# A graph layer's block sums in five loads of 512 runs, with a ring of eight for the sums

**Profile.** One profiled execution on the slowest core, in us unless ns is written; L12 is line 12 of the kernel. 1 busy time (PEld: TensorE's weight loads), 2 busy tenths in 40 slices (PEclk: granted clock), 3 DMA queues, 4 the chain that ended last, 5 costly groups with the idle time before them and its releaser, 6 DMA issues.

```text
span 5578.2 us, 83918 instructions
## 1 busy us (share of the span) xinstructions
PE 3974.2 (71%) x17464; PEld 2314.7 (41%) x17464; DVE 2352.8 (42%) x8236; ACT 754.9 (14%) x1681; POOL 2946.3 (53%) x3119
## 2 busy tenths in 40 slices
PE   4667677677776776776777776677677767776677
PEld 3334344444444443443444444344344434444344
DVE  5334434344444444344444444344344444434444
ACT  3111111111111111111111111111111111111111
POOL 5654555554555555554555554455555555555554
PEclk7567767776777767666767767677776776768678
DMA  7343444343434344444343444343444344343444
GB/s 226 107 102 95 103 99 107 101 103 98 104 100 103 102 102 100 103 103 102 100 109 97 104 103 101 96 107 100 103 102 106 101 105 104 104 107 97 110 103 113
DMA packets 827774, 589.86 MB, mean 106 GB/s; under 512 B 535130, under 2 KB 748654, under 8 KB 826878
## 3 DMA queue, kind: packets, MB, share of 16 engines
q1 hardware_dynamic: 660752, 317.60, 22.0%
q0 software_dynamic: 149520, 255.42, 18.7%
q10 hardware_dynamic: 16990, 11.41, 0.8%
HBM read 429.06 MB, written 155.04 MB: 105 GB/s over the span
## 4 chain that ended last, share of the span: by engine, by line
issue 22%; SPq 20%; another core or an unknown queue 18%; PE 16%; DVE 12%; ACTq 9%; DMA 1%; ACT 1%; DVEq 0%
SPq L930 14%; ACTq L1038 7%; DVE R L1116 5%; PE bank L1199 5%; PE bank L682 4%; PE bank L1212 3%; DVE R L1113 2%; SPq L927 2%; PE bank L1189 2%; DVE E L1100 2%; ACTq L1035 2%; PE bank L725 2%; SPq L646 1%; SPq L738 1%
## 5 line engine op out<-in xcount | busy, mean ns | idle before, releaser
L867 POOL DMA_INDIRECT R<-l_table,src x3031 | 2864.3, 945 | 2529.1 <-DVE R L1116 1749.2
L1199 PE MATMUL bank<-w,hs 100*128 100x192 f32 x6446 | 1715.2, 420 | 445.0 <-DVE R L1116 368.3
L1199 PEld LDWEIGHTS bank<-w,hs 100*128 100x128 f32 x6446 | 1434.6, 251 | 886.4 <-issue 788.6
L1113 DVE TENSOR_TENSOR R<-bank,R 128x256 f32<-128x256 f32 x1558 | 650.0, 417 | 2022.4 <-remote 1402.2
L1212 PE MATMUL bank<-R 128*32 128x320 f32 x6448 | 810.7, 583 | 593.8 <-DVE R L1116 480.0
L1116 DVE TENSOR_TENSOR R<-bank,R 128x192 f32<-128x192 f32 x3116 | 951.1, 346 | 0.0
L979 ACT ACTIVATE hs<-bank 100x512 f32<-100x512 f32 x806 | 438.6, 594 | 3352.6 <-issue 1259.3
L1100 DVE COPY E<-bank 128x320 f32<-128x320 f32 x806 | 392.0, 486 | 752.2 <-remote 423.7
L1189 PE MATMUL bank<-ea,w1s 10*100 10x512 f32 x1612 | 619.7, 854 | 2.7 <-DMA ea<-in_ea_p 1.2
L682 PE MATMUL bank<-ZD 128*128 128x450 f32 x776 | 468.8, 767 | 200.7 <-issue 164.7
L1212 PEld LDWEIGHTS bank<-R 128*32 128x32 f32 x6448 | 156.6, 124 | 861.3 <-issue 465.2
(11 more groups left out here) (114 smaller groups left out, 943.1 us busy)
## 6 DMA issues: line engine op xcount, KB each, us to landing
s_tiles<-E SPq DMA_DIRECT2D x395, 320.0 KB
lone_act<-l_table ACTq DMA_DIRECT2D x7168, 0.6 KB
psc<-l_table SPq DMA_DIRECT2D x3584, 0.6 KB
H<-l_table SPq DMA_DIRECT2D x3072, 0.6 KB
R<-l_table,src POOLq DMA_INDIRECT x3031
ea<-in_ea_p SPq DMA_DIRECT2D x202, 224.0 KB
ZD<-s_tiles SPq DMA_DIRECT2D x97, 384.0 KB
ZD<-s_tiles SPq DMA_DIRECT2D x97, 324.0 KB
```

Of the source, the lines that this page charges most:

```text
L867: PL.indirect_dma_start(out=Y[:, g % NB, t, :], out_offset=None, in_=T, in_offset=bass.IndirectOffsetOnAxis(ap=src[:, k:k + 1], axis=0),). ...
L1113: V.tensor_tensor(p[:, :, :, 0:64], w[:, :, 0:128].rearrange("p t (s c) -> p t s c", s=2), y[:, :, 0:64].unsqueeze(2).to_broadcast([128, n ...
L1199: m = PE.matmul(b[:, o * 192:(o + 1) * 192], hs[:, g % 4, t * 128:(t + 1) * 128], w2[:, :], start=True, stop=True, skip_group_check=True)
```

**Timings so far.**

| what | before |
|---|---|
| time, median of 3 | 5588.81 us |
| profiled execution: time / span | 5582.05 us / 5578.2 us |
| busy PE / DVE / POOL / ACT | 3974.2 / 2352.8 / 2946.3 / 754.9 us |
| granted clock of PE, mean | 0.714 |
| DMA packets, bytes | 827774, 589.86 MB |
| of them under 512 B | 535130 |
| chain of waits: issue / SP's queue / another queue | 22% / 20% / 18% |

**Reference program.**

```python
h = jnp.maximum(_layernorm(x, axis=-1), 0.0)
si0, si1 = _fctp_scalar_attr(x0, x1, a, W_si0, W_si1)
l0, l1 = _fctp_scalar_attr(x0, x1, a, W_l1_0, W_l1_1)
h = jax.nn.relu(edge_length_embedded @ W_fc1 / sqrt(10)) * RELU_GAIN
w0, w1, w2, w3 = split(h @ W_fc2 / sqrt(100))              # 64, 64, 32, 32
y0 = l0[edge_src]; y1 = l1[edge_src]
m0 = w0 * y0 * e0                                          # 64
m1 = (w1 * y0)[:, :, None] * e1[:, None, :]                # 64 x 3
m2 = (w2 * e0)[:, :, None] * y1                            # 32 x 3
m3 = w3 * einsum('eud,ed->eu', y1, e1) / sqrt(3)           # 32
s0, s1, s2, s3 = (segment_sum(m, edge_dst) / 4 for m in (m0, m1, m2, m3))
o0 = (s0 @ W_l2_00 + s3 @ W_l2_10) * a / sqrt(96)
o1 = (s1 x W_l2_01 + s2 x W_l2_11) * a / sqrt(96)
out = x + concat(si0 + 0.5 * o0, si1 + 0.5 * o1)
```

**Patch.** A row of s_tiles has the four factors side by side. A block now loads five contiguous runs of each row (160, 96, 128, 64 and 32 numbers, 480 in all), and the weights pw are laid out to match; before, three loads took nine runs of each row (450 numbers in all). E has eight slots. SP gets 14 row groups. The table ea of edge attributes is loaded for eight groups at once. The tables bas, dsti and src are loaded later in the first stage. To make room, statistics of the first stage lie in E's upper slots, and the row groups share eight semaphores per queue.

```diff
-NROW = 13
+NROW = 14
...
-SLOT = 150
+PARTS = ((0, 0, 0, 160), (160, 480, 160, 96), (256, 800, 320, 128), (384, 1120, 480, 64), (448, 1248, 608, 32))
...
+        E = sb("E", [128, 8, 2 * C])
+        late = E[:, 4:8, :].rearrange("p b c -> p (b c)")
+        st = late[:, 0:6 * NT].rearrange("p (j k) -> p j k", k=6)
...
-        E = sb("E", [128, 4, 2 * C])
-        ZP = 3 * SLOT
...
+            if q == min(12, NQ - 1):
                 AC.dma_start(bas[:, :, :], a["bases"].rearrange("o (g t) -> o g t", t=G).to_broadcast([128, NG, G])
-                             ).then_inc(s_b, 16)
+                             ).then_inc(s_d, 16)
+            if q == min(14, NQ - 1):
                 AC.dma_start(dsti[:, :, :], a["dst_t"].rearrange("p (g t) -> p g t", t=G)).then_inc(s_d, 16)
-            if q == min(14, NQ - 1):
+            if q == min(18, NQ - 1):
                 AC.dma_start(src[:, :], a["src_t"]).then_inc(s_i, 16)
...
-            if q >= 11:
+            for _ in range(0 if q < 15 else 1 if q % 2 else 2):
                 next(pieces, None)
...
-        def pieces_of(z, o, n):
-
-            def rows(at, step, width):
-                return bass.AP(tensor=B.tensor, offset=o + at, ap=[[8 * C, n], [step, 3], [1, width]])
-
-            return ((z[:, :, 96:SLOT], rows(0, 53, SLOT - 96)), (z[:, :, 0:64], rows(3 * C, 2 * C, 64)),
-                    (z[:, :, 64:96], rows(3 * C + 64, 2 * C + 32, 32)))
...
-            z = Z[:, j % 2, :, :].rearrange("p n (k c) -> p (n k) c", c=SLOT)
-            for to, of in pieces_of(z, r0 * 8 * C, 128 * NCH):
-                SP.dma_start(to, of).then_inc(s_z[j % 2], 16)
+            every = B[r0 * 8 * C:(r0 + 128 * NCH) * 8 * C].rearrange("(p c x) -> p c x", p=128, x=8 * C)
+            for to, of, _, n in PARTS:
+                SP.dma_start(Z[:, j % 2, :, to:to + n], every[:, :, of:of + n]).then_inc(s_z[j % 2], 16)
...
-            PE.wait_ge(s_z[j % 2], 48 * (j // 2 + 1))
+            PE.wait_ge(s_z[j % 2], 16 * len(PARTS) * (j // 2 + 1))
...
-                if 4 * q >= NG:
+                if 8 * q >= NG:
                     return
                 if q >= 2:
-                    SP.wait_ge(s_h, 2 * q - 2)
-                SP.dma_start(ea[:, q % 2, :], a["ea_p"][q, :, :]).then_inc(s_ea[q % 2], 16)
+                    SP.wait_ge(s_h, 4 * q - 4)
+                SP.dma_start(ea[:, q % 2, :, :], a["ea_p"][:, 2 * q:2 * q + 2, :]).then_inc(s_ea[q % 2], 16)
...
-                if g % 4 == 1:
-                    load_ea(g // 4 + 2)
+                if g % 8 == 5:
+                    load_ea(g // 8 + 2)
...
-                if g >= 4:
-                    k = stores(g - 3) - 1
+                if g >= 8:
+                    k = stores(g - 7) - 1
                     V.wait_ge(s_out[k % 2], 16 * (k // 2 + 1))
-                V.tensor_copy(E[:, g % 4, :], bank[5 + g % 2][:, 0:2 * C]).then_inc(s_e, 1)
+                V.tensor_copy(E[:, g % 8, :], bank[5 + g % 2][:, 0:2 * C]).then_inc(s_e, 1)
```

More of the change, by code:

```diff
@@ L107, in build @@
     EPS = 1e-5
-    ZW = C + 3 * SLOT
+    ZP = 480
+    ZW = C + ZP
     LAST = -(-n_edges // 128) - (NG - 1) * G
@@ L161, in build @@
         psc = sb("psc", [128, 5, C])
-        st = sb("st", [128, NT, 6])
-        mv = sb("mv", [128, NT, 2])
+        E = sb("E", [128, 8, 2 * C])
+        late = E[:, 4:8, :].rearrange("p b c -> p (b c)")
+        st = late[:, 0:6 * NT].rearrange("p (j k) -> p j k", k=6)
+        mv = late[:, 6 * NT:8 * NT].rearrange("p (j k) -> p j k", k=2)
+        tq = late[:, 8 * NT:11 * NT].rearrange("p (k j) -> p k j", k=3)
         nm = sb("nm", [128, NT])
@@ L167, in build @@
         ar = sb("ar", [128, NT])
-        tq = sb("tq", [128, 3, NT])
         H = sb("H", [128, 2, 4 * C])
@@ L186, in build @@
         bas = R[:, NG * G:2 * NG * G].bitcast(i32).rearrange("p (g t) -> p g t", t=G)
-        ea = sb("ea", [112, 2, GE])
+        ea = sb("ea", [112, 2, 2, GE])
         e4 = sb("e4", [128, 2, EC, G, 4])
         hs = sb("hs", [100, 4, GE])
-        E = sb("E", [128, 4, 2 * C])
-        ZP = 3 * SLOT
         NZ = 2 * NCH * ZP
@@ L480, in test @@
         def test():
-            V.wait_ge(s_b, 48)
+            V.wait_ge(s_b, 32)
             V.tensor_tensor(gap[:, 0, :], bound[:, 0, :], bound[:, 1, :], ALU.subtract)
@@ L486, in test @@
             yield
-            V.wait_ge(s_d, 16)
+            V.wait_ge(s_d, 32)
             for q in range(NCUT):
@@ L611, in turned @@
             return zt[:, q, :]
-        def pieces_of(z, o, n):
-            def rows(at, step, width):
-                return bass.AP(tensor=B.tensor, offset=o + at, ap=[[8 * C, n], [step, 3], [1, width]])
-            return ((z[:, :, 96:SLOT], rows(0, 53, SLOT - 96)), (z[:, :, 0:64], rows(3 * C, 2 * C, 64)),
-                    (z[:, :, 64:96], rows(3 * C + 64, 2 * C + 32, 32)))
         def load_chunk(e, c, part):
             o = ((ends[L] - SPAN) * WIN + 128 * c) * 8 * C
-            z = Z[:, L % 2, c, :].rearrange("p (k c) -> p k c", c=SLOT)
-            to, of = pieces_of(z, o, 128)[part]
-            e.dma_start(to, of).then_inc(s_zc[c], 16)
+            to, of, _, n = PARTS[part]
+            e.dma_start(Z[:, L % 2, c, to:to + n],
+                        B[o:o + 128 * 8 * C].rearrange("(p x) -> p x", x=8 * C)[:, of:of + n]).then_inc(s_zc[c], 16)
         def place_chunk(c):
-            PE.wait_ge(s_zc[c], 48)
+            PE.wait_ge(s_zc[c], 16 * len(PARTS))
             if c == 0:
@@ L643, in load_tiles @@
             r0 = (ends[j] - SPAN if ends[j] > SPAN else 0) * WIN
-            z = Z[:, j % 2, :, :].rearrange("p n (k c) -> p (n k) c", c=SLOT)
-            for to, of in pieces_of(z, r0 * 8 * C, 128 * NCH):
-                SP.dma_start(to, of).then_inc(s_z[j % 2], 16)
+            every = B[r0 * 8 * C:(r0 + 128 * NCH) * 8 * C].rearrange("(p c x) -> p c x", p=128, x=8 * C)
+            for to, of, _, n in PARTS:
+                SP.dma_start(Z[:, j % 2, :, to:to + n], every[:, :, of:of + n]).then_inc(s_z[j % 2], 16)
         def load_nodes(j):
-            z = zz[:, j % 2, :]
-            r = A[j * 128:(j + 1) * 128, :, :]
+            r = A[j * 128:(j + 1) * 128, :, :].rearrange("n k c -> n (k c)")
             if j >= 2:
                 SP.wait_ge(s_t5, j - 1)
[L653 to L658, removed]
+            for to, _, of, n in PARTS:
+                SP.dma_start(zz[:, j % 2, C + to:C + to + n], r[:, of:of + n]).then_inc(s_z[j % 2], 16)
         def places(j, i):
@@ L775, in last_pair @@
                 AC.wait_ge(s_out[b], 16 * ((NSP // 2 + NG - NSP - b + 1) // 2))
-            load_chunk(AC, NCH - 1, 2)
-            load_chunk(SP, NCH - 1, 0)
-            load_chunk(SP, NCH - 1, 1)
+            for part in (0, 4):
+                load_chunk(AC, NCH - 1, part)
+            for part in (1, 2, 3):
+                load_chunk(SP, NCH - 1, part)
             norm(L)
@@ L827, in build @@
             s_rp = sem("s_rp")
-            s_rw = [sem(f"s_rw{i}") for i in range(len(ROW))]
-            s_rwa = [sem(f"s_rwa{i}") for i in range(len(ROWA))]
+            s_rw = [sem(f"s_rw{i}") for i in range(8)]
+            s_rwa = [sem(f"s_rwa{i}") for i in range(8)]
             lone = [psc[:, :, :].rearrange("p q c -> p (q c)")[:, 0:G * C].rearrange("p (t c) -> p t c", t=G),
@@ L903, in store @@
                 SP.dma_start(B[h * 128 * 2 * C:(g + 1) * 128 * 2 * C].rearrange("(q p c) -> p q c", q=n, c=2 * C),
-                             E[:, h % 4:h % 4 + n, :]).then_inc(s_out[k % 2], 16)
+                             E[:, h % 8:h % 8 + n, :]).then_inc(s_out[k % 2], 16)
             def load_raw(r):
@@ L929, in row @@
                 v = bass.RuntimeValue.of_register_unchecked(held_sp[n % RB]).with_bounds(min_val=0, max_val=(NP - 1) * 4 * C)
-                SP.dma_start(lone[i % 2][p:p + 1, t, :].bitcast(u8), TB[:, bass.ds(v, 4 * C)]).then_inc(s_rw[i], 16)
+                SP.dma_start(lone[i % 2][p:p + 1, t, :].bitcast(u8), TB[:, bass.ds(v, 4 * C)]).then_inc(s_rw[i % 8], 16)
                 SP.free_register(held_sp[n % RB])
@@ L967, in build @@
                         stored(g)
-                        for part in range(3):
+                        for part in range(len(PARTS)):
                             load_chunk(SP, c, part)
@@ L1037, in act_row @@
                 v = bass.RuntimeValue.of_register_unchecked(held[n % RA]).with_bounds(min_val=0, max_val=(NP - 1) * 4 * C)
-                AC.dma_start(lone_act[p:p + 1, i % 2, t, :].bitcast(u8), TB[:, bass.ds(v, 4 * C)]).then_inc(s_rwa[i], 16)
+                AC.dma_start(lone_act[p:p + 1, i % 2, t, :].bitcast(u8), TB[:, bass.ds(v, 4 * C)]).then_inc(s_rwa[i % 8], 16)
                 AC.free_register(held[n % RA])
@@ L1162, in build @@
                     elif g in row_of:
-                        V.wait_ge(s_rw[row_of[g]], 16 * GE)
+                        V.wait_ge(s_rw[row_of[g] % 8], 16 * GE * (row_of[g] // 8 + 1))
                     elif g in rowa_of:
```

(47 more changed lines are left out.)

**After the run.** Change in run time: +2.9%.

The changed kernel took 5762.0 us (median of 10 runs, 5746.89 to 5782.51) against 5596.6 us before (10 runs), a ratio of 1.029 with a 95% interval of 1.0268 to 1.0312: 165 us slower.

A forecast was written before the change was run, and what follows sets the result against it. No engine was taken as the limit by itself: PE, DVE and POOL took turns waiting. Ring 175 + loads 50 - columns 31 - row group 20 = 174 us less, giving 5415 us, range 5250 to 5580.

The forecast's parts named there:

- No engine is the limit by itself.: Main loop: PE busy 71% of the span; PE, DVE and POOL take turns waiting for data and buffers.
- The 14th row group: SP's queue and POOL: 512 more issues of some 0.26 us, 133 us, and 5 us off POOL; charged 20 us.
- The ring of eight: DVE's copy into E: eight slots take nearly all 589 us of waits away; 30%, about 175 us, reaches the end.
- The loads: Loads of Z: 199 thousand fewer packets, estimated at 185 us of the DMA engines; about 50 us reach the end.
- the columns: PE's placement: 480 columns for 450 add 31 us to 468.8 us, nearly all on the path.
- The prediction's own strongest rival: SP is the limit, E's waits move to gathers; five issues, more rows, 30 columns make it 5640 us; slower: 0.07.

**Why the prediction was wrong.**

The prediction was 5415 us, faster; the kernel took 5762.0 us. The main cause of the outcome is that SP's queue was already full, and that the change gave it a 14th group of 512 rows to issue. In the kernel before, that edit alone took 5603.1 us to 5731.1 (+128 us); in the changed kernel, undoing it alone gave 5621.5 us for 5762.0 (141 us less). The second cause is the ring of eight: with four slots of it in use the changed kernel took 5678.6 us (83 us less). The rest of the change is a gain: with 13 row groups and four slots of the ring in use the kernel stood at 0.9912 of the kernel before, interval 0.988 to 0.9945. The steps are: 5603.1 us before, +128 for the group to 5731.1, -53 for loads, columns and tables to 5678.6, +83 for the ring to 5762.0. The first three times stand side by side; the last comes from runs beside which the kernel before took 5596.6 us, and by the ratios to the kernel before the group is worth 147 us and the ring 93 us in the changed kernel.

Point by point:

- **"No engine is the limit by itself."** This is the first step that failed. It went by the engines' busy shares (PE 71%), in which SP's queue is not counted, and by that queue's 14% of one chain. In the kernel before SP's semaphore instructions took 163 us of the 5367 us after the first stage, at most 286 us with the gaps in which a wait can hide; the rest it spent issuing, 4465 us of it on rows. The wait list of SP was nearly empty, and that meant a full queue, not an idle one. With one row group less on ACT, and none less on SP, the changed kernel took 5667 us against 5699 us for its repeat, with overlapping intervals, where the kernel before, run beside each, took 5531 and 5532 us; one row group less on SP was worth 141 us. So it is SP's queue and not row issues in general.

- **The 14th row group, charged with 20 us.** It costs 128 us in the kernel before and 141 in the changed one. The issue time was taken as 0.26 us a row, 133 us in all and near the bare price of 0.33 us; the error was to let only 20 of the 133 us reach the end. The mean price, 0.66 us, would have been wrong too: it would make 337 us. A row costs about 0.33 us once POOL has stood still for 2 us and 1.3 us late in a stretch of gathers; with nearly all the gathers left out of the kernel it cost 0.337 us on average. POOL's time in stretches of gathers (gathers less than 0.6 us apart taken together, from 210 us on) was 3575 to 3605 us in every kernel with all its gathers, which fits that the rows of an added group are issued in added time of POOL standing still: 512 x 0.33 is 169 us, an estimate from these numbers. Measured were 128 us for the step from 13 to 14 groups in the kernel before, and 169 and 141 us for the steps from 12 to 13 and from 13 to 14 in the changed one. The Trainium skill (DMA: Bandwidth & Descriptors, section "Issuing engines are not separate DMA queues") says that spreading DMAs over engines saves only the time to initiate them, "usually small relative to the DMA itself". Here it is not small: a packet of 640 bytes took a DMA engine 32 ns (median), and SP 596 ns to issue, so that 7168 rows with their index loads took 4718.6 us of SP's queue.

- **The ring of eight, credited with 175 us.** It costs 83 us with 14 groups, and 1.0028 against 0.9912 with 13, some 65 us. The prediction took all 589 us of idle time ahead of the copy into E as waits that eight slots would remove. They removed only those named as waits for stores: after the change these 165 us were gone, and the unnamed ones had grown by 149 us. And a buffer doesn't make a full queue faster. That the longer ring costs time is shown; why it does is open. With it DVE no longer waits 249 us for stores, PE's idle time ahead of the placements' matmuls grows from 201.8 to 413.4 us, and these matmuls themselves take 505.7 us for 475.6. Placing a block one group later cut that idle time by 71 us only (394.0 to 322.7), did not shorten the matmuls, and brought 19 us with overlapping intervals, too little to decide. SP's rows took 4718.6 us with eight slots and 4618.5 us with four, and POOL's gathers lie in 491 stretches of 7.31 us on average with eight and in 531 of 6.76 us with four, where a row issued late in a stretch is the dearest. But with 13 row groups, where the ring costs some 65 us, the stretches are alike (493 of 7.31 us, 492 of 7.32 us), so their length is not the whole of it. POOL's standing pauses of over 8 us grew from 257 to 471 us with the ring; the later placement cut them from 447 to 289 us for those same 19 us.

- **The loads, credited with 50 us, and the columns, charged with 31.** The mechanism held in its first part: fewer packets and less of the DMA engines' time. PE's placement matmuls went from 468.8 to 505.7 us, 37 us more, but with four slots in use they took 475.6 us, so most of the 37 is not the columns. The shortest placement matmul took 538 ns before and 566 after, the longest 1121 and 1170; over 776 of them 28 to 49 ns are 22 to 38 us, an estimate that has the 31 us in it. The net gain of all that is left of the change was 53 us (5731.1 to 5678.6), where the prediction had 19; no run has the loads alone, so how much of it is theirs is open. Five issues for three cost SP only 23 us more (309.0 against 286.0), and this part also has what the prediction did not count: half as many loads of ea (52 us less of SP's queue) and stores of out that took SP 48 us less.

- **The prediction's own strongest rival** had SP as the real limit and 5640 us. Its main mechanism was right and its price too small; the five loads and 30 columns, which it counted as losses, belong to the part that gained 53 us.

**What to carry to other kernels.**

Add up the sequencer time of every queue that issues many small DMAs, from start to start, before calling a kernel balanced: a queue that hardly waits can be the limit though no page counts it as busy, and a run with less work on it tells. More buffer behind such a queue doesn't make it faster; here the stop moved to PE, which takes its work in order, and the kernel lost 83 us. Price an added issue by what it costs at the margin, here 0.25 to 0.33 us where the mean was 0.66, and ask what the issues compete with.

**What the hardware showed that was not expected.**

POOL's indirect gathers slow down the issues of another engine's queue. SP's row issue with its move took 0.337 us from start to start without gathers and 0.596 us with them, and even the register moves between the issues, 29 ns as a rule, took up to 1.4 us. The cost grows with the time since a stretch of gathers began, from 0.455 us a row in its first 2 us to 1.308 us from 5 to 10 us. What it is that SP waits for there isn't shown by any run, nor whether the gathers' issue or their transfers do it.

With nearly all gathers left out PE was granted 0.89 of its clock in the main loop, against 0.71 in the changed kernel. First the run without gathers, then the changed kernel; the columns are the stretch, its length, busy us and count of PE, PEld, DVE, ACT and POOL, the granted clock, DMA share and GB/s:

```profile
210.00:3800.00 3590.00, 2993.85 (x16588) 1754.13 (x16581) 2200.00 (x7674) 668.39 (x1415) 0.00 (x0) 0.89 0.29 84
```

```profile
210.00:5700.00 5490.00, 3802.07 (x16755) 2182.81 (x16756) 2231.74 (x7756) 679.30 (x1425) 2807.47 (x2971) 0.71 0.37 100
```

Both are means over stretches at the two levels, 1.2 and 2.4 GHz (0.50 and 1.00). For nearly the same matmuls PE was busy 2993.85 of 3590 us (83%) in the one and 3802.07 of 5490 us (69%) in the other, and its commonest matmul (line 1190) took 353 ns on average in the one and 414 ns in the other. So the kernel with the gathers lost PE time twice: in idle time, and in longer matmuls at the lower clock. Whether the idle time is the cause of the lower clock no run separates.
